# Feed-forward of a vision tower: one expert at a time instead of half an expert, with shared accumulator banks

### What does this kernel compute?

```python
logits = jnp.einsum('bnd,esd->bnes', x, phi)
dispatch = jax.nn.softmax(logits, axis=1)
combine = jax.nn.softmax(logits.reshape(B, N, E * S), axis=-1).reshape(B, N, E, S)
slots = jnp.einsum('bnd,bnes->besd', x, dispatch)
h = jax.nn.gelu(jnp.einsum('besd,edh->besh', slots, w1) + b1[None, :, None, :])
y = jnp.einsum('besh,ehd->besd', h, w2) + b2[None, :, None, :]
out = jnp.einsum('besd,bnes->bnd', y, combine)
```

### What was edited?

The schedule counts in whole experts: a pair has four periods instead of eight stages. The first product of an expert is made in one go, 512 hidden units in banks 0 to 3 and the other 256 in banks 4 and 5, with three GELUs of 1024 elements instead of four of 768. In the rest of the period these six banks serve the full-size products, each of a fixed bank. `z` of both halves follows `h` directly, in banks 6 and 7; bank 7 is also the accumulator of `w2`, which now sums one expert only, and a new item `add` adds it to the sum in SBUF on VectorE. The first product waits until all full-size products have been read out. Some buffers of the weights' preparation are freed earlier to make room.

```diff
 HH = HID // 2
+WIDE = 512
 STAGES = 2 * EXPERTS
-        (("y", 0), 0.5), (("y", 1), 1.5), (("l", 0), 2.5), (("l", 1), 3.5),
-        (("t", 0), 3.55), (("t", 1), 4.65), (("expt",), 5.25), (("expc",), 5.26), (("dt",), 6.15))]
-    for s in range(STAGES):
-        items += [(("h", s), s), (("z", s), s + 1.1), (("ze", s), s + 1.1), (("w", s), s - 1.8),
-                  (("w2", s), s + 2.3), (("zt", s), s + 1.4)]
-    items += [(("cd", e), 2 * e - (1.4 if e else 0.85)) for e in range(EXPERTS)]
+        (("y", 0), 0.31), (("y", 1), 0.36), (("l", 0), 0.6), (("l", 1), 1.36),
+        (("t", 0), 1.55), (("t", 1), 2.36), (("expt",), 2.51), (("expc",), 2.52), (("dt",), 3.05))]
+    for e in range(EXPERTS):
+        items += [(("h", e), e), (("cd", e), e - 0.5), (("w2", e), e + 1.7), (("add", e), e + 2.05)]
+        for n in range(2):
+            s = 2 * e + n
+            items += [(("z", s), e + 1.1 + 0.05 * n), (("ze", s), e + 1.1 + 0.05 * n), (("w", s), e - 0.7 + 0.05 * n),
+                      (("zt", s), e + 1.4 + 0.05 * n)]
+    return items + [(("sum", 0), 3.6), (("sum", 1), 3.97), (("sum", 2), 4.47), (("out",), 5.06), (("norm",), 5.47)]
...
+def bank_of(ev):
+
+    kind, i = ev
+    return {"w": i % 2, "zt": 2 + i % 2, "cd": 4, "y": 5 - i, "l": 5, "t": 5}[kind]
+
+READ_BY = (1, 1, 2, 2, 3, 3)
...
-        HB, ZB, OB, MB = 0, 4, 5, 6
+        ZB, OB = 6, 7
...
                     if kind in JOBS:
-                        b = bank(g, r, ev)
-                        if kind in IN_TURN:
-                            wait(pe, m_cp, g.free(r, ev))
+                        b = ps[:, bank_of(ev), :]
+                        wait(pe, h_act, g.given_up(r, ev))
+                        wait(pe, m_cp, g.free(r, ev))
                     if kind == "h":
-                        wait(pe, m_cp, g.ready(r, ("w", i), ("cd", e)))
-                        wait(pe, h_act, g.times(r, 2 * STAGES, 2 * i))
+                        wait(pe, m_cp, g.evicted(r, ev))
+                        wait(pe, h_act, g.times(r, 3 * EXPERTS, 3 * i))
+
+                        def hidden(to, c, cols):
                             for n, (pd, pr) in enumerate(((0, 0), (0, 1), (1, 0))):
                                 for img in range(2):
+                                    ins = mm(to[img], D[IMG[img], i % 2, pd, P * c:P * c + P], R[IMG[img], i % 2, pr, cols],
+                                             start=(n == 0), stop=(n == 2))
+                            return ins
+
+                        for c in range(2):
+                            hidden((ps[:, 2 * c, :], ps[:, 2 * c + 1, :]), c, slice(0, WIDE)).then_inc(h_mm, 1)
+                        for c in range(2):
+                            lo = 256 * c
+                            ins = hidden((ps[:, 4, lo:lo + 256], ps[:, 5, lo:lo + 256]), c, slice(WIDE, HID))
+                        ins.then_inc(h_mm, 1)
                     if kind == "z":
-                        wait(pe, z_cp, g.times(r, STAGES, i))
+                        e, cols = i // 2, slice(HH * (i % 2), HH * (i % 2) + HH)
+                        wait(pe, h_act, g.times(r, 3 * EXPERTS, 3 * e + 3))
+                        wait(pe, z_cp, g.times(r, STAGES, i - 1))
+                        if i % 2:
+                            wait(pe, olink, g.times(r, OLINKS, ADDED[e - 1]) if e else g.times(r - 1, OLINKS, ADDED[3]))
...
                     if kind == "w2":
-                        wait(pe, m_cp, g.ready(r, ("zt", i)))
-                        for x in range(3):
-                            ins = mm(ps[:, OB, 0:E], ZT[:, i % 2, x, :], W2[:, 3 * i + x, :],
-                                     start=(i + x == 0), stop=(i == STAGES - 1 and x == 2))
+                        wait(pe, m_cp, g.ready(r, ("zt", 2 * i + 1)))
+                        for x in range(6):
+                            ins = mm(ps[:, OB, 0:E], ZT[:, x // 3, x % 3, :], W2[:, 6 * i + x, :], start=(x == 0), stop=(x == 5))
...
+                    if kind == "add":
+                        wait(dve, w_mm, g.times(r, EXPERTS, i + 1))
+                        if i == 0:
+                            ostep(ADDED[0], dve.tensor_copy(acc[:, :], ps[:, OB, 0:E]))
+                        else:
+                            ostep(ADDED[i], dve.tensor_tensor(acc[:, :], acc[:, :], ps[:, OB, 0:E], ALU.add))
```

More of the change, by code:

```diff
@@ L866, with __init__, sb @@
 class FeedForwardWeights:
-    def __init__(self, nc, ctx):
-        def sb(name, shape, dt=F32):
-            return ctx.enter_context(nc.sbuf_tensor(name, shape, dt, side="right"))
+    def __init__(self, nc, ctx, raw):
+        def sb(name, shape, dt=F32, to=ctx):
+            return to.enter_context(nc.sbuf_tensor(name, shape, dt, side="right"))
         def sem(name):
@@ L879, in __init__ @@
         self.B2 = sb("FB2", [P, EXPERTS, E])
-        self.PH = sb("PH", [P, SCH, 2 * P])
-        self.FB = sb("FB", [P, EXPERTS * HID])
-        self.RAW = sb("RAW", [P, EXPERTS, HID])
+        self.PH = sb("PH", [P, SCH, 2 * P], F32, raw)
+        self.FB = sb("FB", [P, EXPERTS * HID], F32, raw)
+        self.RAW = sb("RAW", [P, EXPERTS, HID], F32, raw)
         self.phi_in = sem("f_phi_in")
@@ L1389 @@
 HH = HID // 2
+WIDE = 512
 STAGES = 2 * EXPERTS
-ROTATING = 2
 JOBS = ("y", "l", "t", "w", "cd", "zt")
-IN_TURN = ("l", "t", "w", "cd", "zt")
 def pair_items():
-    items = [(item, at - STAGES) for item, at in (
-        (("y", 0), 0.5), (("y", 1), 1.5), (("l", 0), 2.5), (("l", 1), 3.5),
-        (("t", 0), 3.55), (("t", 1), 4.65), (("expt",), 5.25), (("expc",), 5.26), (("dt",), 6.15))]
-    for s in range(STAGES):
-        items += [(("h", s), s), (("z", s), s + 1.1), (("ze", s), s + 1.1), (("w", s), s - 1.8),
-                  (("w2", s), s + 2.3), (("zt", s), s + 1.4)]
-    items += [(("cd", e), 2 * e - (1.4 if e else 0.85)) for e in range(EXPERTS)]
-    return items + [(("sum", 0), 6.97), (("sum", 1), 7.97), (("sum", 2), STAGES + 0.95),
-                    (("out",), STAGES + 1.97), (("norm",), STAGES + 2.97)]
-ORDER = ("h", "z", "ze", "w", "w2", "out", "zt", "y", "l", "cd", "t", "expt", "expc", "dt", "sum", "norm")
+    items = [(item, at - EXPERTS) for item, at in (
+        (("y", 0), 0.31), (("y", 1), 0.36), (("l", 0), 0.6), (("l", 1), 1.36),
[7 more added lines that the diff above has]
+    return items + [(("sum", 0), 3.6), (("sum", 1), 3.97), (("sum", 2), 4.47), (("out",), 5.06), (("norm",), 5.47)]
+ORDER = ("h", "add", "z", "ze", "w", "w2", "out", "zt", "y", "l", "cd", "t", "expt", "expc", "dt", "sum", "norm")
+def bank_of(ev):
+    kind, i = ev
+    return {"w": i % 2, "zt": 2 + i % 2, "cd": 4, "y": 5 - i, "l": 5, "t": 5}[kind]
+READ_BY = (1, 1, 2, 2, 3, 3)
 def ffn_stage(pairs):
@@ L1416, in ffn_stage @@
         for item, at in pair_items():
-            t = round(at + STAGES * r, 3)
-            if 0 <= t < STAGES:
+            t = round(at + EXPERTS * r, 3)
+            if 0 <= t < EXPERTS:
                 found.append((t, ORDER.index(item[0]), item, r))
@@ L1431 @@
 STAGE_JOBS = len(jobs_of((-1, 0, 1)))
[L1434 to L1441, removed]
 class Stage:
@@ L1453, in __init__ @@
             self.first = JOBS_BEFORE_0 if j == 0 else 0
-            self.turn = TURNS_BEFORE_0 if j == 0 else 0
         else:
@@ L1458, in __init__ @@
             self.first = JOBS_BEFORE_1 - (JOBS_BEFORE_0 if last else 0)
-            self.turn = TURNS_BEFORE_1 - (TURNS_BEFORE_0 if last else 0)
     def times(self, r, per, more):
@@ L1473, in job, with earlier, evicted, period @@
         return self.times(-1, STAGE_JOBS, self.first + n)
-    def bank(self, r, ev):
-        return (self.turn + turns_of(self.pairs).index((r, ev))) % ROTATING
-    def free(self, r, ev):
[L1481 to L1489, removed]
+    def earlier(self, r, ev):
+        at = self.events.index((r, ev))
+        return [x for x in self.events[:at] if x[1][0] in JOBS]
+    def evicted(self, r, ev):
+        return self.job(len(self.earlier(r, ev)))
+    def period(self, r, ev):
+        at = self.events.index((r, ev))
+        return [x[1][1] for x in self.events[:at + 1] if x[1][0] == "h"][-1] if 0 in self.pairs else None
+    def given_up(self, r, ev):
+        b, at = bank_of(ev), self.events.index((r, ev))
+        if 0 in self.pairs:
+            return self.times(0, 3 * EXPERTS, 3 * self.period(r, ev) + READ_BY[b])
+        return self.times(-1, 3 * EXPERTS, 3 * EXPERTS) if -1 in self.pairs else None
+    def free(self, r, ev):
+        at = self.events.index((r, ev))
+        for x in reversed(self.events[:at]):
+            if x[1][0] == "h":
+                break
+            if x[1][0] in JOBS and bank_of(x[1]) == bank_of(ev):
+                return self.job(self.jobs[x] + 1)
+        return None
     def ready(self, r, *items):
@@ L1527, in ffn_phase @@
         R = sb("R", [P, 2, 2, HID], F32R)
-        HF = sb("HF", [P, 4, 2, HH])
+        HF = sb("HF", [P, 2, 2, 2, HID])
         ZS = sb("ZS", [P, 2, HH])
@@ L1543, in ffn_phase @@
```

(79 more changed lines are left out.)

### Where does the old version spend its time?

The page is one execution under the profiler, slowest core; times in us unless marked ns, Lnnn a source line. Parts: engine busy times, 40 slices in busy tenths (PEclk is TensorE's granted clock), DMA queues, the critical chain, the costliest instruction groups (busy, mean ns, idle before and its releaser), DMA issues.

```text
span 2397.8 us, 53994 instructions
## 1 busy us (share of the span) xinstructions
PE 2311.5 (96%) x20538; PEld 1586.1 (66%) x20538; DVE 1257.7 (52%) x3141; ACT 1176.5 (49%) x1729; POOL 162.6 (7%) x276
## 2 busy tenths in 40 slices
PE   7999999999998969999999999999999999999998
PEld 4555555555554757777777777777777777777776
DVE  6434343343432655555555555555555555555554
ACT  3545454555654624454445445444544544454443
POOL 2000000000000440000000000000000000000000
PEclk9999999999999979999999999999999999999999
DMA  8988998889873100000000000000000000000000
GB/s 92 151 120 127 126 126 126 122 122 132 128 119 104 28 0 1 4 2 1 3 1 1 1 3 1 1 3 1 1 1 3 1 1 1 3 1 1 3 1 3
DMA packets 58744, 100.02 MB, mean 42 GB/s; under 512 B 36968, under 2 KB 44730, under 8 KB 58619
## 3 DMA queue, kind: packets, MB, share of 16 engines
q1 hardware_dynamic: 58216, 98.18, 27.9%
q10 hardware_dynamic: 405, 0.06, 0.0%
HBM read 18.55 MB, written 2.41 MB: 9 GB/s over the span
## 4 chain that ended last, share of the span: by engine, by line
PE 53%; ACT 6%; issue 2%; DVE 1%; ACTq 0%; POOL 0%; POOLq 0%; DVEq 0%
PE psf L1674 14%; PE psf L1664 12%; PE psf L1707 10%; PE psf L1688 8%; PE psf L1699 4%; PE psf L1680 3%; ACT L1751 2%; ACT L1746 2%; ACT C L1743 1%; PE psf L1704 1%; PE psf L1713 1%; ACT HF L1751 1%; PE psf L1716 1%; DVE ZT L1829 1%; ACT LT L1746 0%
## 5 line engine op out<-in xcount | busy, mean ns | idle before, releaser
L1751 ACT ACTIVATE HF<-psf 128x768 f32<-128x768 f32 x512 | 387.1, 808 | 258.9 <-PE psf L1664 258.5
L1674 PE MATMUL psf<-HF,CT 128*64 128x384 f32 x2048 | 386.9, 499 | 0.3 <-DVE YT L1799 0.3
L1664 PE MATMUL psf<-R,FD 64*128 64x384 f32 x3072 | 339.1, 352 | 7.5 <-ACT HF L1751 7.5
L1707 PEld LDWEIGHTS psf<-FW,YT 128*128 128x128 f32 (+1 forms) x1280 | 212.5, 189 | 135.1 <-issue 133.1
L621 DVE SCALAR_TENSOR_TENSOR GQ<-ps,TQB,GQ 128x512 f32<-128x512 f32 x147 | 101.5, 745 | 374.0 <-PE ps L757 374.0
L1707 PE MATMUL psf<-FW,YT 128*128 128x384 f32 (+1 forms) x1280 | 294.9, 360 | 1.8 <-DVE LT L1815 1.8
L1688 PE MATMUL psf<-FW,ZT 128*128 128x192 f32 x1536 | 291.9, 325 | 0.7 <-DVE ZT L1829 0.7
L1664 PEld LDWEIGHTS psf<-R,FD 64*128 64x128 f32 x3072 | 256.6, 185 | 52.8 <-issue 37.2
L1737 ACT ACTIVATE R<-psf 128x384 fp32r<-128x384 f32 x256 | 125.7, 491 | 297.3 <-PE psf L1707 297.3
L1826 DVE COPY ZS<-psf 128x384 f32<-128x384 f32 x256 | 142.6, 557 | 238.2 <-PE psf L1674 236.9
L1790 DVE TENSOR_TENSOR R<-psf,R 128x384 fp32r<-128x384 f32 x256 | 142.6, 557 | 237.6 <-ACT R L1737 234.9
(11 more groups left out here) (251 smaller groups left out, 2724.0 us busy)
## 6 DMA issues: line engine op xcount, KB each, us to landing
GQ<-G SPq DMA_DIRECT2D x196, 192.0 KB, 5.2
DQ<-D SPq DMA_DIRECT2D x100, 192.0 KB, 7.3
DQ<-Y SPq DMA_DIRECT2D x96, 192.0 KB, 7.6
X<-in_x SPq DMA_DIRECT2D x42, 224.0 KB, 7.9
out_tokens<-fo SPq DMA_DIRECT2D x64, 36.8 KB
FW<-in_fw SPq DMA_DIRECT2D x1, 2304.0 KB, 11.4
RAW<-in_fw SPq DMA_DIRECT2D x4, 384.0 KB, 5.0
RAW<-in_fw SPq DMA_DIRECT2D x8, 192.0 KB, 3.7
```

Of the source, the lines that this page charges most:

```text
L1664: ins = mm(ps[:, HB + 2 * c + img, 0:HH], D[IMG[img], e % 2, pd, P * c:P * c + P], R[IMG[img], e % 2, pr, cols], start=(n == 0), stop=(n = ...
L1674: ins = mm(ps[IMG[img], ZB, 0:HH], CT[:, i // 2 % 2, c, IMG[img]], HF[:, 2 * (i % 2) + c, img, :], start=(c == 0), stop=(c == 1))
L1707: ins = mm(b[:, 0:HH], YT[0:rows, s, py, :], W1[0:rows, pw, HH * i:HH * i + HH], start=(n == 0), stop=(n == 4))
L1751: act.activation(HF[:, 2 * (i % 2) + c, :, :], ps[:, HB + 2 * c:HB + 2 * c + 2, 0:HH], ACT.Gelu_apprx_tanh).then_inc(h_act, 1)
```

### What were the times without the change?

| what | value |
|---|---|
| median of 3 runs | 2397.49 us (2395.25 to 2399.35) |
| time of the profiled execution | 2399.79 us, span 2397.8 us |
| PE busy | 2311.5 us (96%) |
| PEld busy | 1586.1 us (66%) |
| DVE busy | 1257.7 us (52%) |
| ACT busy | 1176.5 us (49%) |
| POOL busy | 162.6 us (7%) |

### What was expected?

TensorE was taken to bound the feed-forward stage at 46.65 us a token pair. Savings of 82 us and stalls of 186 us summed to +104 us at most, put at +80: 2477 us, range 2420 to 2535.

### Did it help?

The kernel now needs 6.0% more time.

The changed kernel takes 2540.68 us (median of 4 runs, 2535.13 to 2545.94) against 2396.37 us before on the same chip. The ratio is 1.0601, with a 95% interval of 1.0575 to 1.0627: slower by 144 us. The profiled execution has a span of 2539.7 us.

What follows compares the result with a forecast made beforehand.

Steps and rivals of the forecast that it cites:

- main mechanism: Feed-forward stage: second product waits for both ZT copies of its own period behind VectorE's in-order work; slower, chance 0.76.
- Size of the waits: TensorE stalls: 1.2 us plain, 2.0 and 1.8 in logits periods, 0.8 with Y transposes; 5.8 us a pair, 186 us.
- Worth of the saved tiling changes: Feed-forward stage: three of six tiling changes per expert go, saving 2.6 us a pair, 82 us over 32 pairs.
- the sum of waits and savings: Whole kernel: -82 us of savings plus 186 us of waits, +104 us at most, put at +80.
- the shared banks: Rival in the follow-ups: shared banks make products wait for GELUs and read-outs, whatever engine copies ZT; no chance given.
- The wide first product: Rival in the follow-ups: wide first product with its 256-column tail is slower than the halves, above 2.5 us an expert.

### Why the prediction failed in size, though its mechanism held

The main cause: in the changed kernel TensorE waits 5.5 us in each of the 32 pairs, above all for the copies of Z's transposes on VectorE (139 of 166 us of waits over 30 pairs), because the second product follows its transposes within the same period while VectorE, in order, first handles the R residuals, logits and maxima of that period. With the copies moved to ScalarE, and nothing else of banks, order or tiling, the kernel took 2421.0 instead of 2540.7 us. With the second product also moved one period later, on operands copied long before, it took 2383.3 us. The kernel before took 2402.4 us beside these two runs, and 2396.4 us beside the changed kernel.

- **Direction and main mechanism: right.** The forecast was slower, because the second product would wait for the ZT copies (of Z's transposes) behind VectorE's list. The trace shows it.
- **Size of the waits: right.** Forecast were 1.2 us in the plain period, 2.0 behind the logits transpose, 1.8 behind the second logits block and 0.8 with the Y transposes; measured 1.01, 1.93, 1.73 plus 0.20 (the first product, in the same period), and 0.76. Summed: 5.8 forecast, 5.5 measured over all pairs. These waits could be told from durations before the change, since each engine's order was known from the item list.
- **Worth of the saved tiling changes: right in sum, in part by luck.** Forecast were 2.6 us a pair from what the first product, the combine product and the R product took beyond their bare matmuls. The work of TensorE between the waits is 2.65 us a pair shorter in the kernel with both edits. But the means of 28 inner pairs, start to start without the waits, split otherwise, 2.5 us there: these three products gave 1.7 us, the transposes and logits products 1.3, and the second product, which the first product now follows, took 0.5 more. The Trainium skill, page "TensorEngine Tiling (Array Packing)", Key Properties, says that a change of tiling mode drains TensorE; this case agrees in that fewer changes take fewer microseconds for the same columns.
- **The failed step: the sum of waits and savings, +104 us, was called the most that could come, and was cut to +80.** It was cut because "part of the chain may overlap better", for which no row stood; no such overlap came. And it was no upper bound: it put the clock of TensorE and the overlap lost around a wait at nothing, without a reason. Measured were +144 us, a time 6 us above the 2535 us at the top of the range; the sum itself gave 2501 us. The two missing terms, 30 and 23 us, follow.
- **A term left out: the clock.** The forecast had no term for it. Behind 18 of the 31 waits of 1.93 us in the stage, the granted clock fell to one half for 3.41 us, and where the fall covered the second product it took 3.90 instead of 2.22 us. At 1.7 us a fall these are 30 us. Without such waits, in the kernels with the copies on ScalarE, with the second product a period later, and with both, the longest wait was 1.6 us and the clock stayed at 1.00 through the stage once it was under way. The Trainium skill, page "TensorE: Matmul & The Clock Gate", Part 1, says that the gate follows how busy TensorE has been recently; the falls right behind the longest waits agree with it. Length is not all that differs: the waits of 1.93 us stand behind 1.7 us of transposes, the longest ones of the other kernels behind the second product. Which of the two counts, no run separates; in the changed kernel no fall began behind the waits of 1.73 us, which also stand behind transposes.
- **A smaller term left out: the overlap lost around a wait.** The page after puts 172.6 us of idle time of the weight load, but 149.4 us of the matmuls, to the wait for the ZT copies (98 times):

```profile
L1704 PE MATMUL psf<-FW,ZT 128*128 128x192 f32 x1536 | 308.0, 355 | 149.4 <-DVE ZT L1844 149.4
L1704 PEld LDWEIGHTS psf<-FW,ZT 128*128 128x128 f32 x1536 | 273.1, 205 | 175.4 <-DVE ZT L1844 172.6
```

The difference, (172.6 - 149.4)/98 = 0.24 us each, is what a wait costs beyond its own length: about 0.7 us a pair and 23 us in all. Reading it as weights that are no longer loaded while the matmuls ahead still run is argued, but the size is borne out by the work between the waits. It is 44.5 us a pair in the changed kernel (50.95 less 5.5 of waits and 0.9 of clock), where three second products a pair wait; some 44.2 us with the copies on ScalarE, where two wait; and 43.7 us with the second product a period later, where none waits.

The account for a pair: +5.3 us of waits (5.5 less 0.24 before), +0.7 of lost overlap, +0.9 of clock (17 of the falls lie between the first and the last pair's reduce: 17 x 1.7/31), -2.65 of tiling changes: +4.25, against 4.30 measured.

The rivals do not carry it, but the shared banks have a part. They stayed in every experiment, and the time came down by over 100 us each time. By the program's waits, though, the combine transposes wait for the Y copies because they use the bank of the second Y transpose, and the first product waits for the last pass over the logits transpose because it needs every bank read out: 0.7 and 0.2 of the 5.5 us a pair in the changed kernel, and 0.7 and 1.0 of the 2.3 us that are left with both edits. The wide first product takes 2.30 us an expert from start to start, less than the two halves' 2.50 before.

### What carries over to other kernels?

Grouping products of one tiling saves tiling changes, but it also pulls dependent products together: list what the engine that evicts has to do, in its own order, between a product and its next reader, and compare it with the work that the fast engine has left. Keep a reader one whole period away from its operand, with a second set of buffers, or give the copies to an engine that is idle just then; here the two together turned +144 us into a gain of 0.7%. When the rows give a sum, don't discount it for an overlap that no row shows, and don't call it the most that can come before each wait has been asked what else it costs. The Trainium skill, page "TensorEngine Tiling (Array Packing)", PSUM Bottleneck, advises to use both ScalarE and VectorE for reading out PSUM, the memory of the accumulator banks; the run with the copies of Z's transposes on ScalarE agrees: 19 us above the kernel before instead of 144.

### What was not expected of the hardware?

Idle stretches of TensorE of 1.93 us, behind 1.7 us of transposes, were followed 18 times in 31 by a half clock of 3.41 us in the changed kernel; in the kernels with the copies moved, with the second product a period later, or with both, whose longest idle stretch was 1.6 us, behind the second product, no fall came once the stage was under way. A wait costs more than its length: some 0.24 us for each wait of the second product, and where the clock fell another 1.7 us.
